# Output projection of two attentions as six f16 products of high and low parts instead of an f32 product

**Profile.** The page is one execution under the profiler, slowest core; times in us unless marked ns, Lnnn a source line. Parts: engine busy times, 40 slices in busy tenths (PEclk is TensorE's granted clock), DMA queues, the critical chain, the costliest instruction groups (busy, mean ns, idle before and its releaser), DMA issues.

```text
span 879.2 us, 23505 instructions
## 1 busy us (share of the span) xinstructions
PE 797.4 (91%) x8680; PEld 597.2 (68%) x8681; DVE 592.3 (67%) x1394; ACT 397.6 (45%) x766; POOL 237.4 (27%) x200
## 2 busy tenths in 40 slices
PE   4969999888997999999899999989999999999993
PEld 2545666565566888775545666657488899999992
DVE  3345687769984777675957888855879755555552
ACT  3243455655341223233414666665777444444440
POOL 0004000010013777771030000001145544444442
PEclk9989799989998999999999999998999999999997
DMA  8874440224445333338626423227247343333331
GB/s 271 133 89 61 51 133 2 81 89 144 144 146 163 106 96 101 100 98 207 113 37 91 79 101 125 71 82 279 66 137 203 68 75 68 64 68 65 66 62 21
DMA packets 72328, 91.41 MB, mean 104 GB/s; under 512 B 14688, under 2 KB 57696, under 8 KB 72256
## 3 DMA queue, kind: packets, MB, share of 16 engines
q1 hardware_dynamic: 56608, 61.11, 29.1%
q0 software_dynamic: 13728, 27.94, 12.6%
q10 hardware_dynamic: 1920, 1.34, 0.5%
HBM read 60.86 MB, written 17.56 MB: 89 GB/s over the span
## 4 chain that ended last, share of the span: by engine, by line
PE 64%; DVE 15%; DMA 7%; issue 5%; ACT 5%; POOL 2%; SPq 1%; POOLq 0%; DVEq 0%; ACTq 0%
PE bank L981 15%; PE bank L994 12%; PE bank L733 5%; DMA out<-arena,put_i 4%; PE bank L753 4%; PE bank L888 3%; PE bank L699 3%; PE bank L544 3%; PE bank L900 2%; PE bank L966 2%; PE bank L588 2%; PE bank L559 2%; DVE arena L1781 2%; DVE neg_max L1487 2%; PE bank L718 1%
## 5 line engine op out<-in xcount | busy, mean ns | idle before, releaser
L994 PE MATMUL bank<-arena 128*128 x1218 | 279.4, 273 | 3.6 <-DVE arena L1794 1.3
L1487 DVE TENSOR_REDUCE neg_max<-bank 128x2 f32<-128x512 f32 (+1 forms) x180 | 117.3, 684 | 30.3 <-PE bank L699 30.1
L1347 ACT ACTIVATE arena<-bank,router_b 128x128 f32<-128x128 f32 x312 | 86.6, 375 | 107.5 <-DMA router_b<-in_exp_b 102.1
L994 PEld LDWEIGHTS bank<-arena 128*128 128x128 f16 x1218 | 118.9, 98 | 12.9 <-issue 10.4
L981 PE MATMUL bank<-att,arena 128*128 128x128 f16 x960 | 104.6, 219 | 0.3 <-issue 0.3
L1185 ACT ACTIVATE arena<-bank 128x1024 f32<-128x1024 f32 x96 | 96.5, 1024 | 11.1 <-PE bank L718 11.0
L981 PE MATMUL bank<-arena 128*128 128x128 f16 x1128 | 97.6, 223 | 2.0 <-issue 2.0
L981 PE MATMUL bank<-attT,arena 128*128 128x128 f16 x912 | 99.3, 219 | 0.0
L1959 POOL DMA_INDIRECT out<-arena,put_i x39 | 67.2, 1722 | 108.3 <-DVE arena L1807 82.4
L981 PEld LDWEIGHTS bank<-att,arena 128*128 x960 | 91.6, 98 | 6.0 <-issue 0.4
L981 PEld LDWEIGHTS bank<-attT,arena 128*128 x912 | 86.6, 98 | 5.6
(11 more groups left out here) (219 smaller groups left out, 1353.0 us busy)
## 6 DMA issues: line engine op xcount, KB each, us to landing
arena<-arena SPq DMA_DIRECT2D x96, 128.0 KB, 5.2
arena<-in_exp_up SPq DMA_DIRECT2D x16, 512.0 KB, 3.8
arena<-in_exp_b SPq DMA_DIRECT2D x39, 128.0 KB, 3.1
arena<-in_ctxT SPq DMA_DIRECT2D x8, 512.0 KB, 7.5
arena<-in_exp_dn SPq DMA_DIRECT2D x16, 256.0 KB, 4.1
xn_d<-arena POOLq DMA_DIRECT2D x8, 512.0 KB, 4.7
arena<-y_d SPq DMA_DIRECT2D x8, 512.0 KB, 8.9
arena<-in_exp_dn SPq DMA_DIRECT2D x4, 1024.0 KB, 5.6
```

Of the source, the lines that this page charges most:

```text
L994: last = mm(yP[u], hidT[u][x][:, k], weights(e, 1, w, k * D, D), start=n == 0, stop=n == n_second - 1)
L1347: last = fn(hid[:, k * P:(k + 1) * P], upP[u][:, half, (k % 4) * P:(k % 4 + 1) * P], ACT.Relu, bias=b1_col[u][:, k:k + 1], scale=1 / WS)
L1487: v.tensor_reduce(neg_max[u][:, column(m * HM):column(m * HM) + 2 * HM - 1:2], mx[m % 2].rearrange("p (h k) -> p h k", h=HM), AX.X, ALU.ma ...
```

**Timings so far.**

- time, median of 3 runs: 873.75 us (873.37 to 873.88)
- the profiled execution's own time: 881.01 us
- its span: 879.2 us
- TensorE (PE) busy: 797.4 us, 91%
- VectorE (DVE) busy: 592.3 us, 67%
- ScalarE (ACT) busy: 397.6 us, 45%
- GpSimd (POOL) busy: 237.4 us, 27%
- mean granted TensorE clock: 0.969 of full

**Computes.**

```python
# layer 0 attention, in windows of 128 tokens
q, k, v = q @ Wq.T + bq, ctx @ Wk.T + bk, ctx @ Wv.T + bv      # split into 16 heads
attn = softmax(einsum('bnqhd,bnkhd->bnhqk', q, k) / 4)
out = einsum('bnhqk,bnkhd->bnqhd', attn, v).reshape(B, L, D)
return out @ out_w.T + out_b                                    # the output projection
...
x = x + L0_xattn(layernorm(x), ctx)
x = x + L0_ffn(layernorm(x))        # 16 experts, top 2, and a shared one
x = x + L1_xattn(layernorm(x), ctx)
x = x + L1_ffn(layernorm(x))        # 8 experts, top 2
```

**Change tried.** In both layers the turned attention tile and the output weights are kept as two f16 parts (high, and what it leaves: low). The weights are scaled by WS = 64 and cut once per layer into the place of `wv`: the high part by ScalarE, the low part by VectorE. In each step ScalarE now copies the turned tile twice, whole (f32) and high (f16), and GpSimd subtracts the high part from the whole to give the low part. TensorE makes six f16 products in place of two f32 ones (each f32 product is two instructions in the profile): four with the tile's high part (`project_high`) and two with its low part (`project_low`). In layer 0 `project_low` stands behind the second half of the values, and VectorE's add, which now also divides by WS, stands behind `keep_maxima`; in layer 1 both stand where the projection and the add stood. The last tile is done as before, in f32. The number of `bias_step` signals per layer goes from 5 to 7; such lines are left out here.

```diff
@@ -160,6 +160,9 @@
         raw_a, raw_b = arena4[:, 0:2048], arena4[:, 2048:4096]
         att_w = sb("att_w", [P, 4, KD, D])
         wv, wo = att_w[:, 2], att_w[:, 3]
+        wo_parts = att_w[:, 2].rearrange("p k d -> p (k d)").bitcast(F16).rearrange("p (s k d) -> p s k d", s=PARTS, k=KD)
+        att_parts = attT[:].rearrange("p k t -> p (k t)").bitcast(F16).rearrange("p (s k t) -> p s k t", s=PARTS, k=KD)
+        att_whole = arena[:, 21184:21440].rearrange("p (k t) -> p k t", k=KD)
         STAGE1 = "a b x a p8 p9 w p15 p10 x t w p15 x t w".split()
         LANDED1 = "a b x a t w w ahead b x t w a x t w".split()
         stages1 = {"a": raw_a, "b": raw_b, "x": xn_buf[:], "t": xnT_buf[:], "w": att_w[:].rearrange("p w k d -> p (w k d)")}
...
@@ -747,10 +750,22 @@
                         last = tr(misc[:, k * P:(k + 1) * P], att[:, k * P:(k + 1) * P], ident)
                     last.then_inc(s["at_mm"], 1)
 
-                def project_out(i):
-                    pe.wait_ge(s["atT_ready"], i + 1)
+                def project_high(i):
+                    pe.wait_ge(s["atT_ready"], 2 * (i + 1))
+                    for w in range(PARTS):
+                        for k in range(KD):
+                            mm(misc[:, 0:D], att_parts[:, 0, k], wo_parts[:, w, k], start=w == 0 and k == 0, stop=False)
+
+                def project_low(i):
+                    pe.wait_ge(s["bo_added"], NC + i + 1)
                     for k in range(KD):
-                        last = mm(misc[:, 0:D], attT[:, k], wo[:, k], start=k == 0, stop=k == KD - 1)
+                        last = mm(misc[:, 0:D], att_parts[:, 1, k], wo_parts[:, 0, k], start=False, stop=k == KD - 1)
+                    last.then_inc(s["op_mm"], 1)
+
+                def project_last():
+                    pe.wait_ge(s["atT_ready"], 2 * T - 1)
+                    for k in range(KD):
+                        last = mm(misc[:, 0:D], att_whole[:, k], wo[:, k], start=k == 0, stop=k == KD - 1)
                     last.then_inc(s["op_mm"], 1)
 
                 def step(i, u):
...
@@ -775,19 +790,23 @@
                     if left > 1:
                         maxima(i + 2, SPREAD[l][NP], SPREAD[l][NP + 1])
                     if not first:
-                        project_out(i - 1)
+                        project_high(i - 1)
+                        if l:
+                            project_low(i - 1)
                     if left > 1:
                         maxima(i + 2, SPREAD[l][NP + 1], NM)
                     if l == 0 and left > 1:
                         turn_maxima(i + 2, u)
                     values(i, u, 1)
+                    if l == 0 and not first:
+                        project_low(i - 1)
 
                 pe.wait_ge(s["nm_ready"], 1)
                 maxima(1, 0, NM)
                 pe.wait_ge(s["kparts_ready"], NC)
                 pe.wait_ge(s["v_ready"], NC)
                 pe.wait_ge(s["qparts_ready"], NC)
-                pe.wait_ge(once["bias_step"], (l + 1) * 5)
+                pe.wait_ge(once["bias_step"], (l + 1) * 7)
 
                 for i in range(T):
                     step(i, i % 2)
...
@@ -798,7 +817,7 @@
                 turn_attention(T - 1)
                 if l:
                     keep_running(bank[:, 2], 1, 2 * P)
-                project_out(T - 1)
+                project_last()
 
             def turn_normal(l, c):
                 s = B[l]
...
@@ -1119,8 +1138,12 @@
                         last = fn(q_parts[c % 2][:, 0, m], qP[:, m], ACT.Identity, bias=bqk[:, 0, m:m + 1])
                     last.then_inc(s["q_hi"], 1)
 
+                def output_high():
+                    act.wait_ge(s["v_mm"], NC)
+                    fn(wo_parts[:, 0], wo, ACT.Copy, scale=WS).then_inc(once["bias_step"], 1)
+
                 def output_bias():
-                    act.wait_ge(once["bias_step"], l * 5 + 1)
+                    act.wait_ge(once["bias_step"], l * 7 + 1)
                     fn(att[:], bank[:, 7, 0:D], ACT.Copy).then_inc(once["bias_step"], 1)
 
                 if l == 0:
...
@@ -1142,6 +1165,8 @@
                         values(c)
                         if c == NC - 2:
                             turned(NC - 1, 1)
+                        if c == NC - 1:
+                            output_high()
                         queries(c)
                 else:
                     keys(0)
...
@@ -1197,7 +1223,9 @@
                 def copy_attention(i):
                     act.wait_ge(s["at_mm"], i + 1)
                     after(act, s["op_mm"], i)
-                    fn(attT[:].rearrange("p k t -> p (k t)"), misc[:, 0:D], ACT.Copy).then_inc(s["atT_ready"], 1)
+                    fn(att_whole.rearrange("p k t -> p (k t)"), misc[:, 0:D], ACT.Copy).then_inc(s["atT_ready"], 1)
+                    if not (isinstance(i, int) and i == T - 1):
+                        fn(att_parts[:, 0].rearrange("p k t -> p (k t)"), misc[:, 0:D], ACT.Copy).then_inc(s["atT_ready"], 1)
 
                 act.wait_ge(s["kparts_ready"], NC)
                 act.wait_ge(s["qparts_ready"], NC)
...
@@ -1425,8 +1453,13 @@
                     dve.wait_ge(s["q_hi"], c + 1)
                     cut_rest(q_parts[c % 2], qP, bqk[:, 0], s["qparts_ready"])
 
+                def output_low():
+                    dve.wait_ge(once["bias_step"], l * 7 + 5)
+                    v.scalar_tensor_tensor(out=wo_parts[:, 1], in0=wo, scalar=WS, in1=wo_parts[:, 0],
+                                           op0=ALU.mult, op1=ALU.subtract).then_inc(once["bias_step"], 1)
+
                 def output_bias():
-                    dve.wait_ge(once["bias_step"], l * 5 + 3)
+                    dve.wait_ge(once["bias_step"], l * 7 + 3)
                     v.tensor_tensor(bvo[:, 1], bank[:, 6, 0:D], bvo[:, 1], ALU.add).then_inc(once["bias_step"], 1)
 
                 if l == 0:
...
@@ -1454,7 +1487,10 @@
                     keys(3)
                     prepare(3, 1, lambda: queries(1))
                     queries(2)
+                    output_low()
                     first_maxima(l, 0, 2)
+                if l == 0:
+                    output_low()
                 queries(NC - 1)
                 dve.wait_ge(s["qparts_ready"], NC)
                 v.memset(attP, 0.0).then_inc(once["bias_step"], 1)
...
@@ -1504,7 +1540,10 @@
                 def add(i):
                     dve.wait_ge(s["op_mm"], i + 1)
                     x = x_res[:, ds(i, 1)].rearrange("p o d -> p (o d)")
-                    v.tensor_tensor(x, misc[:, 0:D], x, ALU.add).then_inc(s["x_att"], 1)
+                    if isinstance(i, int) and i == T - 1:
+                        v.tensor_tensor(x, misc[:, 0:D], x, ALU.add).then_inc(s["x_att"], 1)
+                        return
+                    v.scalar_tensor_tensor(out=x, in0=misc[:, 0:D], scalar=1 / WS, in1=x, op0=ALU.mult, op1=ALU.add).then_inc(s["x_att"], 1)
 
                 chain = routing[l]
 
...
@@ -1522,12 +1561,14 @@
                         maxima(i + 2, u, SPREAD[l][1], SPREAD[l][2 * KW + 1])
                     if isinstance(i, int) and i == 1:
                         dve.wait_ge(s["bo_added"], NC)
-                    if not first:
+                    if l and not first:
                         add(i - 1)
                     if left > 1:
                         maxima(i + 2, u, SPREAD[l][2 * KW + 1], NM)
                     if l == 0 and left > 1:
                         keep_maxima(i + 2)
+                    if l == 0 and not first:
+                        add(i - 1)
                     if isinstance(i, int) and i < 2:
                         return
                     if left > 1:
...
@@ -1927,9 +1968,11 @@
                     pool.wait_ge(s["x_att"], (c + 1) * TC)
                     pool.dma_start(by_token(out, c), x_res[:, c * TC:(c + 1) * TC]).then_inc(once["sum_in"], 16)
 
-                if l:
-                    for c in range(NC - 1):
-                        keep_sum(c)
+                for i in range(T - 1):
+                    pool.wait_ge(s["atT_ready"], 2 * (i + 1))
+                    pool.tensor_tensor(att_parts[:, 1], att_whole, att_parts[:, 0], ALU.subtract).then_inc(s["bo_added"], 1)
+                    if l and i and i % TC == 0:
+                        keep_sum(i // TC - 1)
                 for c in range(NC):
                     pool.wait_ge(s["xn_ready"], NC + c + 1)
                     pool.dma_start(by_token(xn_d[l], c), xn_all[l][c]).then_inc(s["xn_kept"], 16)
```

More of the change, by code:

```diff
@@ L583, in queries @@
                     if c == 0:
-                        pe.wait_ge(once["bias_step"], l * 5 + 4)
+                        pe.wait_ge(once["bias_step"], l * 7 + 4)
                     after(pe, s["qparts_ready"], c)
@@ L596, in output_bias @@
                     last.then_inc(once["bias_step"], 1)
-                    pe.wait_ge(once["bias_step"], l * 5 + 2)
+                    pe.wait_ge(once["bias_step"], l * 7 + 2)
                     for k in range(KD):
```

(2 more changed lines are left out.)

**Predicted.** Steady steps, 14 or so in each attention, were taken to decide, TensorE and VectorE waiting on each other in turn. First attention +7, second -3, end steps +1 took 873.75 to about 878.8 us, range 873 to 884.

**After the run.** Change in run time: +0.64%.

The changed kernel takes 879.70 us (median of 16 runs, 877.35 to 885.47), the kernel before on the same chips 875.05 us (870.47 to 877.78). The ratio is 1.0064, 95% interval 1.0044 to 1.0085: slower by 0.64%, about 5.6 us. Each kernel's single runs spread over 7 to 8 us, so the parts are read from the traces, and the sum from the ratios.

A forecast was written before the change was run, and what follows sets the result against it.

The forecast's parts named there:

- the late add: First attention, each step: the add waits for the last two products, starting near V+1.05 instead of V+0.11 (V: values' second half starts).
- a large loss and a smaller gain: Whole kernel: first attention 7 us slower in 14 steps, second attention 3 us less in 14 steps.
- +7, -3 and +1 us: Sum over the steps: +7 first attention, -3 second attention, +1 given back by the last two steps and the first.
- +0.5 us in each of 14 steps: First attention: the reciprocal starts later and the rest of the step hangs on it, 0.5 us a step, 7 us.
- The way from the start of the values' second half to the reciprocal: First attention, each step: the reciprocal starts at about V+2.60 instead of V+2.05, V being the start of that half.
- a shorter projection gives nothing: First attention: an estimated 0.2 us less on TensorE is not gained, since turning the maxima waits for the reduction.
- VectorE's own queue: First attention: behind the late add stand statistics (about 0.4 us), the first reduction (0.69) and then the reciprocal.
- -3 us in 14 steps: Second attention: six f16 products hold TensorE about 0.65 us instead of 1.06; a bank wait leaves 0.2 gain a step.
- +1 at the ends: Second attention: the last two steps and the first give back about 1 us of the gain.
- off the path: Second ScalarE copy in idle time, weight cutting behind the query projection, GpSimd subtraction (0.6 to 0.8 us) in a microsecond slot.

**Why the prediction was right in its direction and partly by luck in its size.**

Main cause: in the first attention the two products with the low part stand behind the second half of the values and the residual add stands behind them, so the add starts a microsecond later in each step, and the reciprocal behind it 0.2 us later in a full step and 0.5 to 0.7 us in each of the last four. With only the products and the add put back to their old places, all six f16 products, the second ScalarE copy and the GpSimd subtraction kept, the kernel took 0.9999 of the time before (0.9977 to 1.0020), against 1.0064 (1.0044 to 1.0085) for the full change.

1. **Forecast 878.8 us, slower by 5 us; measured slower by 0.64%, about 5.6 us.** The direction and the reason named (the late add) came out. Changing only the first attention gave 1.0079, changing only the second 0.9972: the split into a large loss and a smaller gain was right as well. That the size came out so closely is partly luck. The forecast was made up of +7, -3 and +1 us in the steps; these measured +4.8, -2.4 and +0.2, which makes 2.6 and not 5, and the other 3 us of the measured 5.6 lie outside the terms of the forecast (point 6).

2. **First attention, forecast +0.5 us in each of 14 steps, 7 us in all; measured +4.8 us, unevenly spread.** The 15 steps between first and last reciprocal take 84.79 us in place of 80.00: +2.3 in the first eleven (0.21 each) and +2.5 in the last four. In the full steps one term was mis-sized and one step of the argument wrong. The way from the start of the values' second half to the reciprocal was put at 2.60 us and took 2.39, because successive VectorE instructions start 0.34 us apart where each is recorded with 0.42 (the forecast added the full lengths); before it was 2.05. And the forecast held that a shorter projection gives nothing, since the turning of the maxima waits for a reduction. In the kernel before it didn't wait for the reduction: the f32 projection in front of it ended 0.1 us later. So the shorter projection gave 0.1 us: from the last reduction to the values it is 0.95 us in place of 1.06. Thus 0.34 lost less 0.11 gained leaves 0.2.

3. **The path behind the late add, forecast as VectorE's own queue (statistics, reduction, reciprocal); that is half of it.** With the statistics moved ahead of the add the full steps still took 5.46 us (5.49 in the changed kernel). There a second chain is just as long: one PSUM bank holds first the projection's result and then the next tile's turned sums, TensorE's turning back waits for the add to empty it (12 waits, 2.6 us in all, none before), and the reciprocal waits for the turning. Only in the last four steps, where the cutting of experts' weights (1.7 us) or the gathering of statistics also queues behind the add, did the earlier statistics give time back, 1.4 us. There the forecast's queue is the path: in the step of tile 12 the statistics start 0.69 us later than before, counted from the reduction, and so does the reciprocal.

4. **Second attention, forecast -3 us in 14 steps and +1 at the ends; measured -2.2.** The projection holds TensorE for 0.85 us in place of 1.06, as forecast, and the steps are shorter by 0.21 us. The 11 full ones give 2.4 us; the last four cost 0.2, where the forecast put a loss of 1 us at the ends.

5. **Copies, cutting of the weights and GpSimd: forecast off the path.** Right for the full steps: the subtraction took 0.67 us (estimated 0.6 to 0.8) and in the first attention ended 0.9 us before the low products. With the low products moved right behind the high ones, TensorE stood idle 0.4 us for GpSimd; that took up what the shorter products give, and the full steps were at 5.30 us against 5.28 before. In the last two steps, without maxima, it is not free: with the products in their old places they took 10.56 us in place of 9.88, which no run splits between GpSimd, the second copy and the six products. That the cutting of the output weights ahead of the first attention is hidden isn't shown: the first reciprocal came at 87.9 to 90.9 us in the three profiles with the first attention as before, and at 89.8 to 91.8 us in the five with it changed, 1.3 us later in the mean, with as large a spread within each group.

6. **Not in the forecast: the clock.** The steps add up to +4.8 - 2.2 = +2.6 us, less than the measured 5.6 (3.9 to 7.4). The changed kernel was granted a mean TensorE clock of 0.9764 over 24 runs, the kernel before 0.9792 over 58. Within the kernels of this study a mean clock lower by 0.01 went with a run longer by about 5.5 us, so 0.0028 is worth an estimated 1.5 us, give or take 1, and 2.6 + 1.5 = 4.1 us lies inside the interval; what may be lost ahead of the first attention (point 5) would fill part of the rest. The same sum of steps and clock, each against the runs of the kernel before beside it, gives 7.1 us for the kernel with only the first attention changed (measured 6.9), -2.4 for the one with only the second (-2.5), 0.0 for the one with products and add put back (-0.1) and 2.1 for the one with the statistics ahead (3.0). The Trainium skill, "TensorE: Matmul & The Clock Gate", section "What's actually happening", says that the throttled state is the default and activity releases it. TensorE's busy time fell from 793.0 to 789.5 us in profiles at nearly the same clock, which goes the same way. But that the lower activity causes the lower clock isn't shown, and one pair of runs speaks against so simple a rule: with only the first attention changed TensorE was busy for 791.5 us at a mean clock of 0.9747 over 6 runs, with only the second changed for 791.3 us at 0.9793 over 12, no lower than the 0.9789 of the kernel before beside them. The clock was lower in each kernel whose first attention was changed, even with the products put back (0.9763 over 12 runs). Why is open.

**What to carry to other kernels.**

Splitting a job so that its second half fits a later slot moves its result, not only its work: look at who waits for the result, and which buffer it keeps. Here two short products (0.39 us for both), put 1 us later, held a PSUM bank and a queue of VectorE and made the first attention 4.8 us longer; in their old place, with the wait for GpSimd that the move avoids, it was 0.75 us longer. When two chains end together, taking an instruction out of one gives next to nothing (0.03 us a step here); read both ends before you cut, and read the short last steps apart from the full ones.

**What the runs showed of the hardware that was not expected.**

- Successive VectorE instructions without a wait between them start earlier than the recorded length of the first: 0.34 us for one of 0.42. From the add over the statistics and the reduction to the reciprocal it is 1.28 us, where the three recorded lengths add up to 1.53.
- The granted clock of one and the same kernel differs from run to run: 0.967 to 0.983 in the changed kernel, where the run at 0.967 took 885.5 us and the one at 0.983 877.7 us. Two profiles of single executions can stand in the wrong order (here 879.2 us before and 875.9 us after) though the slower kernel is the second.
- With the six products in the second attention, four of five profiled executions had a fall of the granted clock to 0.5 near the end of that attention, which made one step 1.4 us longer; none of three with the f32 projection there had one. Over all their runs the kernel with only the second attention changed had no lower mean clock (0.9793 against 0.9789), so whether the change brings these falls stays open.
